# A sparse first FFN whose GpSimd engine writes a scratch tile after each of its indirect DMAs

**Profiler page.** One profiled execution on the slowest core, in us unless ns is written; L12 is line 12 of the kernel. 1 busy time (PEld: TensorE's weight loads), 2 busy tenths in 40 slices (PEclk: granted clock), 3 DMA queues, 4 the chain that ended last, 5 costly groups with the idle time before them and its releaser, 6 DMA issues.

```text
span 2168.1 us, 37951 instructions
## 1 busy us (share of the span) xinstructions
PE 1898.9 (88%) x11764; PEld 1411.9 (65%) x11764; DVE 1388.9 (64%) x4768; ACT 1206.0 (56%) x2974; POOL 1096.9 (51%) x1212
## 2 busy tenths in 40 slices
PE   3466667978998998998998998998999999999998
PEld 1245546855666666666666665665666688888887
DVE  5334232675577587587586585685674478888887
ACT  6345533845656656556557556556555545555554
POOL 3533332327358368268267277276354444444444
PEclk8678878989999999999999999999999999999999
DMA  8546557721022022021031031031013101111110
GB/s 285 189 158 233 197 185 246 253 91 60 1 72 57 6 80 54 1 89 45 1 91 42 1 96 37 1 96 37 1 50 122 34 23 40 40 40 40 40 40 30
DMA packets 106575, 173.64 MB, mean 80 GB/s; under 512 B 13296, under 2 KB 64904, under 8 KB 105480
## 3 DMA queue, kind: packets, MB, share of 16 engines
q1 hardware_dynamic: 83336, 118.42, 16.8%
q0 software_dynamic: 20736, 52.52, 7.9%
q10 hardware_dynamic: 2304, 0.28, 0.1%
HBM read 80.33 MB, written 90.84 MB: 79 GB/s over the span
## 4 chain that ended last, share of the span: by engine, by line
PE 49%; DVE 16%; issue 11%; ACT 9%; POOL 8%; another core or an unknown queue 3%; DMA 2%; SPq 1%; DVEq 0%; ACTq 0%; POOLq 0%
PE bank L721 6%; PE bank L723 5%; PE bank L722 5%; PE bank L1010 4%; PE bank L999 4%; PE bank L970 4%; PE bank L981 4%; PE bank L941 3%; PE bank L878 2%; ACT prob L1307 2%; PE bank L863 2%; POOL prob L1981 2%; DVE x L1576 1%; DVE st L1400 1%
## 5 line engine op out<-in xcount | busy, mean ns | idle before, releaser
L1981 POOL TENSOR_TENSOR prob<-prob,rden 128x512 f32<-128x512 f32 x320 | 337.1, 1054 | 452.3 <-DVE rden L1782 448.7
L1307 ACT ACTIVATE prob<-prob,nmax 128x256 f32<-128x256 f32 x512 | 255.9, 502 | 403.2 <-DVE nmax L1764 395.4
L1764 DVE CUSTOM_DVE_ANT_0 prob<-bank,mask 128x256 f32<-128x256 f32 x512 | 195.5, 418 | 103.7 <-PE bank L970 102.0
L1651 DVE SCALAR_TENSOR_TENSOR xb<-bank,gate,xb 128x256 f32<-128x256 f32 x512 | 211.8, 476 | 56.8 <-PE bank L723 56.4
L970 PE MATMUL bank<-kT,qT 64*128 64x256 f32 x1024 | 213.0, 432 | 23.0 <-DVE nmax L1764 22.1
L1914 POOL TENSOR_TENSOR hl<-hf,hh 128x512 fp32r<-128x512 f32 x128 | 164.8, 1293 | 113.6 <-ACT hh L1110 109.1
L1934 POOL DMA_INDIRECT spots_d<-xb,spot x128 | 125.9, 984 | 186.6 <-DVE spot L1501 149.7
L981 PE MATMUL bank<-ident,prob 128*128 128x128 f32 x1280 | 199.0, 278 | 21.6 <-POOL prob L1981 21.6
L981 PEld LDWEIGHTS bank<-ident,prob 128*128 128x128 f32 x1280 | 153.6, 142 | 81.2 <-POOL prob L1981 34.5
L1776 DVE COPY probT<-bank 128x512 f32<-128x512 f32 x160 | 110.2, 689 | 118.1 <-PE bank L981 117.2
L1109 ACT ACTIVATE hf<-bank,b1s 128x512 f32<-128x512 f32 x128 | 88.2, 689 | 170.6 <-PE bank L723 167.3
(11 more groups left out here) (254 smaller groups left out, 5020.5 us busy)
## 6 DMA issues: line engine op xcount, KB each, us to landing
xin<-spots_d SPq DMA_DIRECT2D x85, 256.0 KB
made_d<-yout SPq DMA_DIRECT2D x85, 256.0 KB
x<-in_L_attn_x SPq DMA_DIRECT2D x8, 1024.0 KB
x_d<-x SPq DMA_DIRECT2D x8, 1024.0 KB, 4.4
xb<-x_d SPq DMA_DIRECT2D x16, 512.0 KB, 3.8
out<-xb SPq DMA_DIRECT2D x16, 512.0 KB, 3.0
xb<-in_L_attn_x SPq DMA_DIRECT2D x7, 1024.0 KB, 5.8
spots_d<-zeros SPq DMA_DIRECT2D x24, 256.0 KB
```

Of the source, the lines that this page charges most:

```text
L1307: act.activation(prob[j % NP][:, h, :], src, ACT.Exp, bias=nmax[:, j % 4, h:h + 1], scale=-1.0 if light else 1.0, accum_out=den[:, j % 4, ...
L1651: dve.scalar_tensor_tensor(out=x, in0=bank[ob][:, (t % 2) * D:(t % 2 + 1) * D], scalar=gate[:, k % 2, t, e:e + 1], in1=x, op0=ALU.mult, op ...
L1764: ins = dve.tensor_tensor_reduce(prob[j % NP][:, h, :], bank[g % NS][:, 0:KEYS], mask[:, which, :], -1.0, 3e38, ALU.add, ALU.min, nmax[:, ...
L1981: pool.tensor_tensor(prob[j % NP][:, :, :], prob[j % NP][:, :, :], rden[:, j % 4, :].unsqueeze(2).broadcast_to([P, 2, KEYS]), ALU.mult).th ...
```

**Timings so far.**

| | before |
|---|---|
| median of three executions | 2167.85 us (2166.41 to 2172.57) |
| the profiled execution's own time | 2169.82 us |
| its span in the profile | 2168.1 us |
| granted TensorE clock, mean of the span | 0.956 |
| TensorE (PE) busy | 1898.9 us, 88% |
| VectorE (DVE) busy | 1388.9 us, 64% |
| ScalarE (ACT) busy | 1206.0 us, 56% |
| GpSimd (POOL) busy | 1096.9 us, 51% |

**Task.**

```python
def _L0_ffn_ref(x, router_w, router_b, W1, b1, W2, b2):
    routing_weights = softmax(x @ router_w + router_b, axis=-1)
    top_k_weights, top_k_indices = jax.lax.top_k(routing_weights, 2)
    top_k_weights = top_k_weights / jnp.sum(top_k_weights, axis=-1, keepdims=True)
    routing_mask = zeros_like(routing_weights).at[b_idx, t_idx, top_k_indices].set(top_k_weights)
    h1 = gelu(jnp.einsum('btd,nde->btne', x, W1) + b1)
    out_per_expert = jnp.einsum('btne,nef->btnf', h1, W2) + b2
    return jnp.sum(out_per_expert * routing_mask[..., None], axis=-2)

x = x + 0.5 * _L0_ffn_ref(_layernorm(x), ...)
x = x + _L0_attn_ref(_layernorm(x), ...)
x = x + 0.5 * _L0_ffn_ref(_layernorm(x), ...)
```

**Modification.** After each send, and after each of the 16 fetches of row 0, GpSimd fills a tile of its own, 128 partitions by 512 float32, with zeros. Nothing reads the tile. Each fill waits for the one before it. The tile lies where a tile of a later stage will lie. The fetches of later rows and the other indirect DMAs are as before.

```diff
+        apart = at("apart", [P, 2 * D], F32, xf_off)
...
-        s_home, s_b2all, s_xa0, s_share = sem("homes"), sem("b2_all"), sem("xa_ld_first"), sem("shares")
+        s_home, s_b2all, s_xa0, s_share, s_apart = sem("homes"), sem("b2_all"), sem("xa_ld_first"), sem("shares"), sem("apart")
...
                 pool.indirect_dma_start(spots_d[batch_of_row(r)], bass.IndirectOffsetOnAxis(spot[:, r, c, t:t + 1], 0), xb[r % 4][:, t, :], None).then_inc(s_sc[r % 4], 16)
+                pause(2 * T * r + i)
+
+            def pause(n):
+                if n > 0:
+                    pool.wait_ge(s_apart, n)
+                pool.memset(apart[:, :], 0.0).then_inc(s_apart)
...
                 for i in GOT0.get(tau, ()):
                     fetch(0, i)
+                    pause(2 * T * ROWS + i)
```

**Effect.** The kernel now needs 3.7% less time.

| | before | after |
|---|---|---|
| median of four executions | 2168.27 us (2166.41 to 2172.57) | 2088.84 us (2087.63 to 2093.12) |
| ratio, 95% interval | | 0.9634 [0.9614, 0.9655] |
| profiled execution's own time, span | 2169.82, 2168.1 us | 2087.82, 2086.0 us |
| first block load of the first FFN | at 85.1 us | at 93.7 us |
| start of the last hidden matmul of its blocks (L863, L865 after) | at 438.1 us | at 359.8 us |

The kernel is 79 us faster. Of the 82 us between the spans, 78 lie ahead of the last hidden matmul of the first FFN's blocks. The page's slices of after: from the third to the seventh, all in the first FFN, TensorE and ScalarE are busier than before, and the granted clock of TensorE is at 9 from the third slice on, except for an 8 in the eighth.

What follows compares the result with a forecast made beforehand. The prediction took stalls that come with GpSimd's bursts, not busy time, as the bound. 70 us for the stalls, less 12 for the first batch, less about 15 for transfers and order, gave 43 us: 2125 us, range 2085 to 2205.

Steps and rivals of the forecast that it cites:

- stalls of 11 to 13 us in the second half of the bursts: In GpSimd's send bursts: pieces of the wait chain no traced instruction accounts for, said to set the end, not busy time.
- the attention stage: There GpSimd computes between its indirect DMAs, TensorE is busy 24.4 us of 30, and the stall does not come.
- instructions or block transfers: In the bursts: something the other engines need, one of these two, seems not to be served until the burst ends.
- 12 us for the first batch: Rows 0 and 1, one run of 32 sends: fills make its end, which releases the first blocks, 12 us later.
- 70 for the stalls: Gain if fills let other engines through: three chain pieces, 36 us, go, and remaining bursts bring about as much again.
- 15 for transfers and order: Deduction from the gain across the bursts: about 15 us given back to transfers and to order.
- the forecast's strongest rival: Stall hangs on burst length alone; eight rows and fetches each end 6 us later: 2215 us; slower by over 0.3%: 0.33.

Runs made afterwards that it cites:

- fills behind every fourth: The changed kernel with a full fill only behind every fourth send and fetch, in place of every one: 2150.16 us, ratio 0.9892 to the kernel before.
- halves: The kernel before, without fills, each send split into two of half the bytes, 32 sends a row: 2324.52 us, ratio 1.0740.

**Why the prediction was right in direction and short in size.**

The main cause: the kernel before made GpSimd issue its indirect DMAs one every 1.27 us, and some 10 us into a burst of 16 of them TensorE, ScalarE and VectorE came nearly to rest until it ended; TensorE worked at most 2.5 us of each of five such stalls of 10 to 13 us. The fill stretches the period to 1.67 us, and the stalls are gone: between the first block load and the last block's hidden matmul the first FFN takes 266.1 us (93.7 to 359.8) instead of 353.0 (85.1 to 438.1).

- *What bounds the stage.* The forecast read stalls of 11 to 13 us in the second half of the bursts as the bound, not busy time. That held: ScalarE's waits for TensorE at the tile `xa` that the profile puts down to no known releaser, 53.7 us before, are absent after.
- *Why a fill helps.* The forecast leaned on the attention stage, where GpSimd computes between its DMAs and no stall comes. The observation was right, but it is not the computing that counts: with a fill of one element, computing between every two DMAs at an unchanged period of 1.264 us, the kernel took 1.0037 of the time before. Without any fill, but with each DMA waiting for the landing of an earlier one, it took 0.9769. The time between the DMAs counts.
- *What the others lack.* The forecast named instructions or block transfers. It is not room in the DMA engines: with sends of half the bytes at the same period the stalls grew (ratio 1.0740), and went on while the DMA engines were 17% busy. Nor were block transfers merely served late: SyncE, which issues the block loads, itself waited 67.8 us ahead of them with no known releaser from 85 to 370 us, and not at all so after. The Trainium skill, "Runtime: NRT & Kernel Launch", section "Instruction fetch mechanics", says that each sequencer fetches its instructions by a DMA queue of its own, and that the cost of crossing a block of them is mostly hidden. The trace shows an instruction packet inside a stall (one from 103 to 113 us), and stalls that ended without one: no instruction packet moved from 156 to 193, from 263.5 to 291 and from 293 to 324 us, each of which holds a whole stall (of rows 4, 6 and 7) and the restart behind it. So no late packet of instructions ended these three. What the trace shows to be late is the handing over from engine to engine: in one stall ScalarE, idle and waiting for TensorE alone, starts the copy of a result 12.4 us after TensorE's matmuls ended, and after the change at most 3.1 us after. SyncE's register operation ahead of each block load, 0.037 us in the median, took up to 0.71 us before and at most 0.042 us after; it is 0.69 us and more at its longest in each kernel with a period below 1.4 us (one-element fills, fills behind every fourth, halves) and 0.042 us in all others. By what way GpSimd's issuing slows the handing over and single instructions stays open; no run took it apart.
- *The price of the fills.* Estimated at 12 us for the first batch, whose blocks wait for 32 sends. Measured: the last of these sends goes out 12.9 us later (90.8 for 77.9), but the first block load only 8.6 us later. Before, it came 7.2 us behind that send, as SyncE issued the last of its stores of zeros only at 82.5 us, having taken some 0.7 us for most single instructions from 62 to 82 us; after, it came 2.9 us behind.
- *The size.* The forecast was 2125 us, a gain of 43 us: 70 for the stalls, less 12, less 15 for transfers and order; measured were 79, near the lower end of the range in time, 2085 us, as all three terms erred to the same side. The 70 was near for the stalls behind the first batch: three pieces of the chain before are 35.8 us, and those of the bursts of rows 4, 6 and 7 and of the fetches 10.6, 9.9, 11.4 and 6.8, together 74.5. The mis-sized step is the deduction of 15: where 70 less 15, 55 us, were forecast, the blocks' stretch became 86.9 us shorter (353.0 less 266.1), 12 more than the pieces and not 15 less. Two changes are seen beside that. The 32 sends of the first batch had stalls of their own, pieces of 23.1 us in the chain that held up the routing of later rows too; after, row after row was routed earlier, so that rows 0 to 4 were sent in one run, row 2 from 92.5 us on, right behind row 1, where before it had come 15.7 us behind. And the clock rose: from 85 to 370 us the granted clock was 0.93 in mean for 0.82, between its levels of 1.2 and 2.4 GHz, and from 85 to 350 us one hidden matmul took 389 ns for 415. How the 12 us divide between these two was not tried.
- *The other side.* A stall that hangs on the length of the burst alone, the forecast's strongest rival, would have brought 2215 us. Bursts became longer, and the stalls went away.

The fetches carry their part: with fills behind the sends alone the ratio was 0.9684 for 0.9634 of the whole change, and a stall of 5.1 us stood in the unspaced fetches.

**What to carry to other kernels.**

When several engines rest at once while GpSimd issues indirect DMAs in a row, look at the period of the DMAs before the bytes, and give them distance: here, from 1.27 us, a period of 1.46 us brought four fifths of the gain and 1.67 us all of it. Waiting for landings served less than a fill of fixed length (ratio 0.9769 for 0.9634), as a wait for one took up to 7.65 us; useful GpSimd work in place of the fill was not tried. An idle share that the chain puts down to nothing it knows is a place to search, not noise.

**What the runs showed of the hardware that had not been expected.**

- Sends of 128 rows take a period of 1.267 us at 1 KB a row and 1.262 us at 512 B: their pace is not set by their bytes. This agrees with the Trainium skill, "DMA: Bandwidth & Descriptors", section "SWDGE vs HWDGE vs iDMA", by which GpSimd's cores compute the descriptors of its DMAs in software. Whether the rows described in a microsecond or GpSimd's own activity holds up the others, these runs don't separate: both kernels describe as many rows in a microsecond.
- In 24.7 us of a burst of 32 sends of 64 KB, 1.26 us apart, TensorE worked 2.55, VectorE 0.69 and ScalarE 0 us, with DMA engines that were mostly empty in the second half of that time. In the bursts of 16 sends of 128 KB the stall begins 9 to 12 us behind the first send and ends 1 to 4 us behind the start of the last.
- In the stalls before, ScalarE, idle and waiting for TensorE alone, went on some 12 us after TensorE's matmuls had ended, and a register operation of SyncE took up to 0.71 us for 0.04.
- Behind an indirect DMA the next one starts 0.30 us later, behind a fill 0.16 us later, 0.19 us behind one of one element; a fill of 0.12 us between them thus costs nothing (a period of 1.264 us for 1.267).
